# State-space stage: skip term formed on TensorE, delta times input on VectorE, and state sums taken four units behind the scan

## The edit

The skip term is no longer made on VectorE. D is spread once into four diagonal matrices of 128 by 128, and TensorE multiplies the input by them, as true fp32 products accumulated into y, in place of turning a finished product by the identity. The product u of delta and the input moves from GpSimd to VectorE, and there one unit behind each addition that finishes delta, at units 28, 30, 32 and 34 where GpSimd had it at 30, 32, 34 and 36. TensorE takes the sums four units behind the scan in place of three, so the last four sums of a batch come in the first four units of the next; the addition of y to x moves from unit 4 to unit 5, and the skip products from units 13, 14, 21, 22 to 14, 15, 21, 23.

```diff
-    skip_out = m.sb("skip_out", [P, 2, SEQ])
+    skip_diag = m.sb("skip_diag", [P, KT, P])
...
-    NCONST = 4
+    NCONST = 4 + KT
...
-        def u_of(f, par, j):
-            pool.wait_ge(s["delta_done"], f * KT + j + 1)
-            at_least(pool, s["misc_full"], f * PIECES)
-            nc.gpsimd.tensor_tensor(u[:, j], delta[:, par, j], gated_h[:, par, j], ALU.mult).then_inc(s["u_done"], 1)
...
-                for j in range(KT):
-                    u_of(0, 0, j)
...
-                if more and i in (30, 32, 34, 36):
-                    u_of(b + 1, 1 - par, (i - 30) // 2)
...
-                at_least(act, s["skip_done"], (f - 1) * KT)
+                at_least(act, s["skip_summed"], (f - 1) * KT)
...
+        for j in range(KT):
+            nc.vector.tensor_scalar(skip_diag[:, j], ident[:], skip[:, j:j + 1], None, ALU.mult).then_inc(s["const_set"], 1)
...
+        def u_of(f, par, j):
+            dve.wait_ge(s["delta_done"], f * KT + j + 1)
+            at_least(dve, s["misc_full"], f * PIECES)
+            nc.vector.tensor_tensor(u[:, j], delta[:, par, j], gated_h[:, par, j], ALU.mult).then_inc(s["u_done"], 1)
...
-        def skip_of(b, par, j):
-            at_least(dve, s["skip_summed"], b * KT + j - 1)
-            nc.vector.tensor_scalar(skip_out[:, j % 2], gated_h[:, par, j], skip[:, j:j + 1], None,
-                                    ALU.mult).then_inc(s["skip_done"], 1)
...
+                for j in range(KT):
+                    u_of(0, 0, j)
...
-                if i == 4 and last != 0:
+                if i == 5 and last != 0:
                     add_y(b - 1)
-                if i in (10, 11, 18, 19):
-                    skip_of(b, par, (10, 11, 18, 19).index(i))
...
+                    if i in (28, 30, 32, 34):
+                        u_of(b + 1, 1 - par, (i - 28) // 2)
...
-        def sum_skip(b, j):
-            pe.wait_ge(s["skip_done"], b * KT + j + 1)
+        def sum_skip(b, par, j):
             for t in range(TT):
-                last = nc.tensor.matmul(y_ps[t][:, j * P:(j + 1) * P], skip_out[:, j % 2, t * P:(t + 1) * P], ident[:],
-                                        start=False, stop=False, is_transpose=True, skip_group_check=True)
+                last = nc.tensor.matmul(y_ps[t][:, j * P:(j + 1) * P], gated_h[:, par, j, t * P:(t + 1) * P], skip_diag[:, j],
+                                        start=False, stop=False, skip_group_check=True)
             last.then_inc(s["skip_summed"], 1)
...
-                if i < 3 and last != 0:
-                    sum_out(b - 1, UN - 3 + i)
+                if i < 4 and last != 0:
+                    sum_out(b - 1, UN - 4 + i)
                 if 8 <= i < 12:
                     sum_out(b, 2 * (i - 8))
                     sum_out(b, 2 * (i - 8) + 1)
                 if i >= 12:
-                    if i == 12:
-                        sum_out(b, 8)
-                    sum_out(b, i - 3)
-                if i in (13, 14, 21, 22):
-                    sum_skip(b, (13, 14, 21, 22).index(i))
+                    sum_out(b, i - 4)
+                if i in (14, 15, 21, 23):
+                    sum_skip(b, par, (14, 15, 21, 23).index(i))
...
-        for i in range(UN - 3, UN):
+        for i in range(UN - 4, UN):
             sum_out(BATCH - 1, i)
```

More of the change, by code:

```diff
@@ L234, in state_space @@
         "scaled_done", "c_stored", "c_in0", "c_in1", "c_in2", "c_in3", "diag_done", "decay_done", "drive_full", "scan_done", "out_done",
-        "skip_done", "skip_summed", "summed", "x_added")}
+        "skip_summed", "summed", "x_added")}
     block = m.ctx.enter_context(nc.Block())
```

## The program it belongs to

```python
def _ssm_forward(x, W_in, W_dt, b_dt, A_log, D):
    A = -jnp.exp(A_log)
    dbc = jnp.einsum('bld,od->blo', x, W_in)
    delta_lr, Bm, Cm = jnp.split(dbc, [DT_RANK, DT_RANK + D_STATE], axis=-1)
    delta = jax.nn.softplus(jnp.einsum('blr,dr->bld', delta_lr, W_dt) + b_dt)
    delta_A = jnp.exp(delta[..., None] * A)
    delta_B_x = delta[..., None] * Bm[:, :, None, :] * x[..., None]
    ...
    _, h = jax.lax.associative_scan(combine, (delta_A, delta_B_x), axis=1)
    y = jnp.einsum('bldn,bln->bld', h, Cm) + x * D
    return y

h = _layernorm(x, axis=-1) * (1 + ca) + sa
x = x + ga * _L0_attn_ref(h, L0_attn_W_in, L0_attn_W_dt, L0_attn_b_dt, L0_attn_A_log, L0_attn_D)
```

## Where the time went without the edit

| | |
|---|---|
| time before, median of three | 3135.94 us (3131.27 to 3143.73) |
| the profiled execution, its own time | 3135.05 us |
| its span in the trace | 3133.1 us |
| granted TensorE clock, mean | 0.931 |
| busy: TensorE, VectorE, ScalarE, GpSimd | 2699.6, 2067.8, 1636.0, 1608.0 us |
| scans of the state-space stage (L523), first start to last start | 98.5 to 900.6 us |
| additions of y to x (L536), first start to last start | 208.2 to 908.7 us |

### Profiler output for the unedited kernel

How to read it: one execution, slowest core, us unless ns; L and a number is a source line. 1 busy time by engine, 2 the same in 40 slices (tenths; PEclk the granted TensorE clock), 3 DMA queues, 4 the chain that set the end, 5 groups by cost and what they waited for, 6 DMA issues and landing times. The chain is left out here.

```text
span 3133.1 us, 58680 instructions
## 1 busy us (share of the span) xinstructions
PE 2699.6 (86%) x18432; PEld 2175.9 (69%) x18433; DVE 2067.8 (66%) x3405; ACT 1636.0 (52%) x4182; POOL 1608.0 (51%) x1477
## 2 busy tenths in 40 slices
PE   5788888888859766999989999599999999589978
PEld 1677777777746514777777777488888888468856
DVE  2698898888965466888878887344444444434455
ACT  1878886888743204888878888411111111123322
POOL 0699998999976533555555655211122211370053
PEclk7899999999989868999999999799999999599989
DMA  3121222112233501111111110311222211574477
GB/s 125 55 85 55 69 82 83 62 62 71 75 98 114 201 22 62 62 49 42 50 55 55 49 42 28 131 51 47 72 78 78 78 62 54 195 225 162 160 239 228
DMA packets 144040, 282.85 MB, mean 90 GB/s; under 512 B 19650, under 2 KB 21186, under 8 KB 143628
## 3 DMA queue, kind: packets, MB, share of 16 engines
q1 hardware_dynamic: 131220, 237.43, 22.9%
q0 software_dynamic: 12544, 41.95, 4.2%
HBM read 188.77 MB, written 90.55 MB: 89 GB/s over the span
## 5 line engine op out<-in xcount | busy, mean ns | idle before, releaser
L352 POOL TENSOR_TENSOR state_out<-state,c_row 128x512 f32<-128x512 f32 x512 | 656.8, 1311 | 68.2 <-DVE state L523 45.2
L523 DVE TENSOR_TENSOR_SCAN state<-decay,drive_ps 128x512 f32<-128x512 f32 x512 | 599.5, 1204 | 88.7 <-PE drive_ps L650 64.6
L1400 POOL TENSOR_TENSOR a_prob<-a_prob,a_inv 128x512 f32<-128x512 f32 x256 | 292.3, 1142 | 295.0 <-DVE a_inv L1597 295.0
L1473 ACT ACTIVATE a_prob<-a_prob,a_top 128x128 f32<-128x128 f32 x1024 | 397.2, 394 | 69.3 <-DVE a_top L1583 68.1
L437 ACT ACTIVATE decay<-delta,a_neg 128x512 f32<-128x512 f32 x512 | 355.2, 715 | 79.8 <-DVE state L523 79.3
L661 PE MATMUL y_ps<-ssm_ident,state_out 128*128 128x128 f32 x2048 | 318.2, 282 | 50.8 <-POOL state_out L352 40.8
L661 PEld LDWEIGHTS y_ps<-ssm_ident,state_out 128*128 128x128 f32 x2048 | 237.2, 144 | 110.3 <-POOL state_out L352 89.8
L2094 ACT CAST f_a_hi<-f_turned 128x512 fp32r<-128x512 f32 x64 | 34.5, 589 | 378.4 <-PE f_turned L2363 378.4
L431 ACT ACTIVATE u_times_b<-delta_xT,bT 128x512 f32<-128x512 f32 x320 | 228.0, 712 | 6.0 <-PE drive_ps L652 5.8
L652 PE MATMUL drive_ps<-ssm_ident,u_times_b 128*128 128x128 f32 x1280 | 202.1, 284 | 25.8 <-ACT u_times_b L431 13.3
L650 PE MATMUL drive_ps<-diag_b,delta_xT 128*128 128x128 f32 x1536 | 206.5, 278 | 6.2 <-issue 3.8
(11 more groups left out here) (362 smaller groups left out, 6774.9 us busy)
## 6 DMA issues: line engine op xcount, KB each, us to landing
c_row<-scratch_c_rows SPq DMA_DIRECT2D x128, 256.0 KB, 3.2
m_x<-scratch_sorted_h SPq DMA_DIRECT2D x72, 256.0 KB, 2.6
scratch_sorted_y<-m_y SPq DMA_DIRECT2D x72, 256.0 KB, 2.3
x_in<-in_x_rows SPq DMA_DIRECT2D x8, 1024.0 KB, 5.7
x_res<-in_x_rows SPq DMA_DIRECT2D x8, 1024.0 KB, 6.3
scratch_x<-x_res SPq DMA_DIRECT2D x8, 1024.0 KB, 5.4
b_x<-scratch_x SPq DMA_DIRECT2D x8, 1024.0 KB, 7.3
scratch_z<-b_z SPq DMA_DIRECT2D x8, 1024.0 KB, 5.2
```

Source lines behind the costliest of these rows:

```text
L352: nc.gpsimd.tensor_tensor(out_n[:, i % RING], state[:, i % RING], c_row[:, n % 4], ALU.mult).then_inc(s["out_done"], 1)
L523: nc.vector.tensor_tensor_scan(state[:, slot], decay[:, slot], drive_ps[bank_of(i)][:], 0.0, ALU.mult, ALU.add).then_inc(s["scan_done"], 1)
L1400: nc.gpsimd.tensor_tensor(prob[:, i], prob[:, i], inv[:, i].rearrange("p (a k) -> p a k", k=1).broadcast_to([P, 4, P]), ALU.mult).then_inc ...
L1473: last = nc.scalar.activation(prob[:, i, k], prob[:, i, k], ACT.Exp, scale=-1.0, bias=top[:, i, k:k + 1], accum_out=sums[:, i, k:k + 1])
```

## Expected

TensorE was taken to bound each batch's first stretch and GpSimd the second; a 3.3 us gain less a 1.5 us loss nets 1.8 us a batch, about 15 us over eight, so 3121 us, range 3098 to 3145.

## On the chip

Run time stayed within half a per cent, down by 0.42%.

The kernel after the change takes 3122.75 us (median of 10 executions, 3109.59 to 3126.99), the kernel before 3135.98 us (median of 10) beside it: a ratio of 0.9958, 95% interval 0.9941 to 0.9974, or 13 us less. The forecast was 3121 us.

The account below looks back on a forecast made before the run.

Parts of the forecast that it names:

- GpSimd sets the pace of the whole stretch behind unit 28, and without its four u products that stretch shrinks by 3.3 us: Second stretch of a batch, 68.1 us: GpSimd, busy 64.97, limits it; losing 5.6 us of u shortens it to 64.8.
- The forecast's sum: Second stretch: VectorE, risen to 61.7 us busy, plus the pacing engine's 3.1 us idle time gives 64.8 us.
- Later sums give nothing in that stretch: Second stretch: no gain was counted from later sums; only one sum leaving the first stretch counted, 0.4 us.
- VectorE pays 1.02 us for each u: Second stretch: four u products on VectorE, each priced like an addition of two SBUF tiles, 1.02 us.
- TensorE pays 1.9 us for the true products: First stretch: four true fp32 skip products issue in 0.90 us each against 0.43 for a turn, costing 1.9 us more.
- One sum moved out of units 8 to 28 gives 0.4 us back: First stretch, where TensorE sets the pace: one sum moved out returns 0.4 us a batch.
- Skip work leaving VectorE gives nothing in the first stretch: First stretch: VectorE sheds four skip products of 1.19 us, but it isn't the limit there.
- a loss of 1.5 us: First stretch, on TensorE: 1.9 us for true products less 0.4 for the moved sum, about 1.5 us a batch.

## Afterwards

### Why the forecast of the total was right although its largest terms were off

The forecast was 15 us less, 3121 us; the kernel takes 3122.75 us, 13 us less. The total held, but the gain in one stretch of a batch and the loss in the other were both sized too large, and by luck the errors cancelled. Over the stage, seven batches became 1.6 us shorter each (102.42 to 100.78 us from first scan to first scan) and the last one 2.8 us, 14.3 us together.

**The main cause.** The time came out of a wait for GpSimd late in each batch. TensorE runs its instructions in one order, a drive and then the sum of an older unit. GpSimd, the fullest engine there (66.30 of 70.80 us), was by then some 4 us behind the scan, TensorE stood at the sums (its weight loads for them waited 40.3 us for GpSimd in four batches before, 2.8 us after), the next drives came late and VectorE waited for them. The kernel before in VectorE's timeline, units 60 to 63 of a batch (start, duration, count, in brackets the idle time in front and what ended it):

```profile
500.64 2.55 DVE L523 TENSOR_TENSOR_SCAN state<-decay,drive_ps 128x512 f32<-128x512 f32 x2 [0.48 <-PE drive_ps L650]
504.11 2.55 DVE L523 TENSOR_TENSOR_SCAN state<-decay,drive_ps 128x512 f32<-128x512 f32 x2 [0.92 <-PE drive_ps L650]
```

TensorE's timeline of the kernel before shows what made the second of these waits: a sum (L661) that stood for GpSimd's product, and the drive (L650) behind it, which ended just before the scan could start at 504.11:

```profile
500.88 1.06 PE L650 MATMUL drive_ps<-diag_b,delta_xT 128*128 128x128 f32 x8
502.52 0.66 PE L661 MATMUL y_ps<-ssm_ident,state_out 128*128 128x128 f32 x4 [0.59 <-POOL state_out L352]
503.01 1.06 PE L650 MATMUL drive_ps<-diag_b,delta_xT 128*128 128x128 f32 x8
```

The kernel after scans through the same units without a stop:

```profile
490.05 10.35 DVE L521 TENSOR_TENSOR_SCAN state<-decay,drive_ps 128x512 f32<-128x512 f32 x9
```

From the scan of unit 47 to unit 8 of the next batch the kernel before took 36.05 us and the kernel after 34.69; over seven batches that is 9.5 of the 14.3 us. TensorE's clock doesn't make this: in the third batch it was 1.00 in both kernels, with 35.12 and 34.06 us. Moving u alone brought 34.88 and the kernel to 3123.9 us; taking the sums four behind alone brought 34.62 and 3122.73 us (3136.49 before, beside both). Both together, with the skip as before, brought no more, 34.68. They are two ways out of one wait: the first lets GpSimd be less late (at unit 61 its product began 4.2 us after the end of that unit's scan in the kernel before, 3.0 us with u moved), the second lets TensorE go one unit further before it needs GpSimd, which is then 5.2 us late. In the next stretch, where TensorE is full (32.66 of 32.90 us), GpSimd has to wait for VectorE and makes up its arrears. That this is why the unit of freedom pays again in each batch is argued, not shown.

**GpSimd sets the pace of the whole stretch behind unit 28, and without its four u products that stretch shrinks by 3.3 us: wrong in part, and too large.** From unit 28 to unit 8 of the next batch the time fell by 2.0 us (66.61 to 64.64). GpSimd was the fullest engine over this stretch, but it didn't set the pace all along. From unit 28 to 45 VectorE was busy without a break already before the change; from unit 47 to the end of the batch it had idle time, and GpSimd had none. The windows view shows both stretches of the second batch (length, then busy us of PE, PEld, DVE, ACT, POOL), before and after:

```profile
249.58:274.35 24.77, 19.32 (x149) 16.01 (x148) 24.77 (x30) 22.19 (x37) 24.70 (x20) 1.00 0.11 34
280.53:303.50 22.97, 20.12 (x166) 18.13 (x166) 21.11 (x22) 16.44 (x27) 22.97 (x19) 1.00 0.17 48
```

```profile
247.62:274.35 26.73, 20.71 (x149) 17.27 (x148) 26.73 (x34) 22.40 (x37) 25.00 (x19) 0.94 0.13 40
278.08:299.98 21.90, 20.07 (x170) 18.75 (x171) 21.65 (x23) 17.12 (x29) 21.90 (x18) 1.00 0.15 48
```

So the new products on VectorE fell where it was full and cost time at once: units 28 to 45 take 1.6 us longer a batch in the mean. What pays for that, beside the main cause, is a wait that the forecast had not named: the normalisation at unit 46 no longer waits 1.5 us for the reciprocal deviation that GpSimd makes behind its products (units 45 to 47: 5.81 to 3.60 us). GpSimd itself got back less than the 5.6 us that u had cost it: the times of its instructions, added up, fell by 3.9 us a batch (97.4 to 93.5, mean of the second to the sixth batch), because its products of state and C rose from 1318 to 1335 ns on average and its diagonals from 1050 to 1134 (300 to 700 us of the two traces).

The forecast's sum, VectorE's busy time with the new products and the idle time of the fullest engine, was also taken from a stretch 2.7 us too short (68.1 us of 70.80). Over the whole of it the same sum gives a gain of 1.9 us; this batch gained 1.5 (70.80 to 69.30). Even that nearness is partly luck: VectorE's products were cheaper than in the sum, and the fullest engine stood idle for 5.8 us after the change where the sum kept 4.5.

**Later sums give nothing in that stretch: missed.** The forecast gave them only the one sum that leaves units 8 to 28. With the sums taken four behind and nothing else, the time from unit 47 to unit 8 of the next batch fell by 1.4 us (36.05 to 34.62) while GpSimd kept all its u products. So GpSimd's relief, from which the forecast took its whole gain in this stretch, was enough for the result but not needed for it.

**VectorE pays 1.02 us for each u: too large.** It pays 0.66.

**TensorE pays 1.9 us for the true products: too large.** The size of one was right, 0.89 us of issue against 0.43. But of four, two fall where TensorE waited 0.56 us for ScalarE's delta and cost nothing in the end. With the true product replaced by a turn the stretch from unit 8 to 28 takes 34.76 to 34.84 us instead of 35.65 to 35.75 in the batches with a clock of 1.00 in both kernels, so the price is 0.9 us a batch; over the stage the two kernels are 6.8 us apart.

**One sum moved out of units 8 to 28 gives 0.4 us back: right.** With the sums alone four behind, the stretch fell by 0.7 us in the mean (35.66 to 34.93), but by 0.45 us in the two batches with a clock of 1.00 in both kernels (35.20 to 34.75 in the seventh). The rest is the clock, which fell in five of seven batches of the one trace and in one of the other.

**Skip work leaving VectorE gives nothing in the first stretch: right.** With the skip part alone VectorE was ahead by 1.7 us at unit 12 and had lost that and 0.9 more by unit 28, and the kernel took 3137.33 us against 3136.49. In the whole change the skip part is a loss: without it the stage took 783.1 us from first to last scan, with it 787.8. The kernels point the same way, 3111.27 us or a ratio of 0.9931 (0.9917 to 0.9945) without it and 0.9958 (0.9941 to 0.9974) with it; but their intervals overlap, and only 4.7 us of the difference lie in the stage.

So two errors met in each batch: a gain of 3.3 us was forecast where 2.0 came, and a loss of 1.5 us where 0.4 came (35.66 to 36.10 us from unit 8 to 28 in the mean; 35.20 to 35.67 in the fourth batch, at a clock of 1.00 in both).

### What to carry to other kernels

Where one engine issues in a fixed order, its waits for a late partner can be ended by making the partner faster or by giving the order one unit more of slack; try the slack first, since it costs no work, and don't add the two gains up. The engine that is fullest over a stretch need not set the pace in each part of it: look for the one without idle time, part by part. Price added work by the stretch in which it lands: work that falls into a wait of the same engine is free, and work in a stretch where that engine is full costs all of it. Undo each part of a bundled change alone: here one of three parts took back 4.7 of the 19.0 us that the other two had earned in the stage. And compare short stretches at the same granted clock: 0.3 us a batch of a difference between two traces was the clock alone.

### What the runs showed of the hardware

**VectorE waited through several GpSimd instructions.** The skip product of the kernel before is one `tensor_scalar` of 128x512 fp32. It took 0.46 us undisturbed and 3.71 here (VectorE's timeline):

```profile
420.99 3.71 DVE L528 TENSOR_SCALAR skip_out<-gated_h,skip_d 128x512 f32<-128x512 f32 x1
425.75 0.46 DVE L528 TENSOR_SCALAR skip_out<-gated_h,skip_d 128x512 f32<-128x512 f32 x1
```

GpSimd's timeline beside it:

```profile
415.73 8.68 POOL L352 TENSOR_TENSOR state_out<-state,c_row 128x512 f32<-128x512 f32 x7
425.90 5.24 POOL L352 TENSOR_TENSOR state_out<-state,c_row 128x512 f32<-128x512 f32 x4 [1.49 <-DVE state L523]
```

It ended at 424.70, just after GpSimd had run out of scanned states at 424.41. With the sums alone four behind, GpSimd was later still and the same product took 5.03 us:

```profile
414.36 5.03 DVE L528 TENSOR_SCALAR skip_out<-gated_h,skip_d 128x512 f32<-128x512 f32 x1
```

The Trainium skill, "SBUF — State Buffer", section "Who interferes with whom", has VectorE in its two-port modes, or with two SBUF inputs, and GpSimd contend for one pair of ports, and says of the loser that it waits until the other's instruction ends. The trace agrees in kind, but the wait spans some three GpSimd instructions of 1.24 us, so here the measured 3.7 to 5.0 us decide. In the kernel before 16 of the 32 skip products took over 0.8 us, and each of them ended 0.28 to 0.29 us after the end of a GpSimd instruction. Six took 3.6 us or more, until GpSimd ran out of work; others got in sooner between two GpSimd instructions (1.10 us at 436.39). What decides between the two no run shows. The same shows in small: a copy of 32 elements (mod_now) took 0.25 us before, where it started 0.2 us before the end of a GpSimd instruction, and 1.25 after, where one had just begun, and the addition that finishes delta took 0.66 or 1.64 us in one batch of the kernel after.

**A true fp32 product of 128x128 by 128x128 issued in 0.22 us, a turn of the same size in 0.11** (0.89 and 0.44 us for four), with two records of 275 ns and weight loads of 192 ns in place of one of 273 and 141, in stretches with a granted clock of 1.00, which is 2.4 GHz.
